# Layer 0's softmax behind the first products, its sums in the tail, and earlier transposes around layer 1's attention

### What is the reference?

```python
# layer 0: 5 sampled keys per query and head, at learned positions, interpolated
w0, w1 = (1.0 - dx)[..., None], dx[..., None]
sk = 0.5 * (w0 * _gather_pad0(Kh, i0) + w1 * _gather_pad0(Kh, i1))
sv = 0.5 * (w0 * _gather_pad0(Vh, i0) + w1 * _gather_pad0(Vh, i1))
scores = jnp.einsum('bhqd,bhqkd->bhqk', Qh / math.sqrt(HD), sk)
attn = jax.nn.softmax(scores, axis=-1)
ctx = jnp.einsum('bhqk,bhqkd->bhqd', attn, sv)
...
x = x + _L0_xattn_ref(ctx_1024, ctx_1024, _layernorm(x), mask, ...)   # ends with @ Wo.T + bo
x = x + _L0_ffn_ref(_layernorm(x), ...)                               # quantised gated FFN
x = x + _L1_xattn_ref(_layernorm(x), ctx_1024, ...)                   # plain attention, 77 keys
x = x + _L1_ffn_ref(_layernorm(x), ...)                               # 8 experts, top 2
```

### What does the change do?

Layer 0: the tables' second side holds the difference of the two neighbours, so that scores and weights each lose a subtraction. In VectorE's program the batch 0 softmax stands behind a unit's first product and sum, no longer ahead of it, and its exponent on ScalarE moves from q = 1 to q = 3. All of batch 0's context sums follow the last unit, and two groups of warming matmuls go. The bias `bo` is added to the residual by GpSimd, not by rank-1 matmuls on TensorE. ScalarE copies the first context ahead of the last exponent.

Layer 1: the waits of the warming matmuls on `var_done` go, the query projection is cut into parts of 1, 3 and 4 tiles, the residual add and statistics of the first half stand two units earlier, and `values(1)` is cut in two around the transposes and gate logits.

```diff
+        Q1_PARTS = (((3, 5, 0, 1), (4, 7, 1, 4)), ((5, 7, 4, 8),))
...
 project0:    -start=False, stop=True
              +start=(t % 4 == 0), stop=True
...
-                if u == NK:
-                    pe.wait_ge(wsel_in_s, 16)
-                    keep_warm(5, identb[:], warm, 3)
-                if u == NK + 1:
-                    keep_warm(3, identb[:], warm, 3)
-                if u == len(UNITS) - 2:
-                    pe.wait_ge(t8_sb, 2)
-                    pe.wait_ge(val_done, 1)
-                    context_sum_T(0)
-            for q in (1, 2, 3):
+            pe.wait_ge(wsel_in_s, 16)
+            pe.wait_ge(t8_sb, 2)
+            for q in range(QT):
                 pe.wait_ge(val_done, q + 1)
                 ins = context_sum_T(q)
             ins.then_inc(cT_ps, 1)
-            for c in range(2):
-                mm(bank(2 + c).rearrange("p (t d) -> p t d", d=D), acc[0:1, 0:P], f2("bo")[0:1, :].unsqueeze(1).broadcast_to([1, 4, D]),
-                   start=True, stop=False, skip_group_check=True)
+            keep_warm(2, identb[:], warm, 3)
             project0(0)
...
-            keep_warm(8, identb[:], warm)
-            pe.wait_ge(var_done, 5)
-            keep_warm(6, identb[:], warm)
-            pe.wait_ge(var_done, 6)
-            keep_warm(3, identb[:], warm)
+            keep_warm(7, identb[:], warm)
...
                 rows_to_T(2, c, 6)
+                if c == 0:
+                    keep_warm(2, identb[:], warm)
                 pe.wait_ge(xT_sb, 4 + c + 1)
                 if c == 1:
-                    pe.wait_ge(q_sb, 3)
-                mm(bank(7), f2("wq1"), xT[:, c * 512:c * 512 + 512], start=True, stop=True).then_inc(q_ps, 1)
+                    pe.wait_ge(q_sb, 4)
+                for n, b, t0, t1 in Q1_PARTS[c]:
+                    mm(ps[:, b, (t0 - 4 * c) * P:(t1 - 4 * c) * P], f2("wq1"), xT[:, t0 * P:t1 * P],
+                       start=True, stop=True, skip_group_check=True).then_inc(q_ps, 1)
...
-            pe.wait_ge(xres1, 1)
-            values(1)
...
             pe.wait_ge(s_read, HT)
-            pe.wait_ge(pT_sb, 2 * HT)
             rows_to_T(3, 0, 1)
+            pe.wait_ge(xres1, 1)
+            values(1, 0, 2)
             logits(0)
+            values(1, 2, 4)
             hidden(0)
...
 softmax_start:
-                link(v.tensor_tensor(a0, qb[:, :, :, :, 1], qb[:, :, :, :, 0], ALU.subtract))
-                link(v.tensor_tensor(a0, a0, dxb, ALU.mult))
+                link(v.tensor_tensor(a0, qb[:, :, :, :, 1], dxb, ALU.mult))
...
 softmax_end:
-                link(v.tensor_tensor(a0, a1, s1.unsqueeze(2).broadcast_to([P, q1 - q0, NK, H]), ALU.mult))
...
-                link(v.tensor_tensor(wa[:, :, :, :, 1], a0, dxb, ALU.mult))
-                v.tensor_tensor(wa[:, :, :, :, 0], a0, wa[:, :, :, :, 1], ALU.subtract).then_inc(wab_done, 1)
+                link(v.tensor_tensor(wa[:, :, :, :, 0], a1, s1.unsqueeze(2).broadcast_to([P, q1 - q0, NK, H]), ALU.mult))
+                v.tensor_tensor(wa[:, :, :, :, 1], wa[:, :, :, :, 0], dxb, ALU.mult).then_inc(wab_done, 1)
...
-                    if u == NK and q == 0:
-                        softmax_start(0, 0, QT)
-                    if u == NK + 1 and q == 0:
-                        softmax_end(0, 0, QT, 1)
                     if q % 2:
                         score_part(u, q - 1)
+                    if u == NK and q == 1:
+                        softmax_start(0, 0, QT)
+                    if u == NK + 1 and q == 1:
+                        softmax_end(0, 0, QT, 1)
...
-                if u == HT // 2 + 5:
+                if u == HT // 2 + 3:
                     add_half(0)
                     row_stats(0)
-                if u == HT // 2 + 6:
+                if u == HT // 2 + 4:
                     normed(3, 0)
-            values_copy(1)
...
             split_x(0)
+            values_copy(1)
             gate_start(0)
...
 ScalarE:
-                    if u == NK and q == 1:
+                    if u == NK and q == 3:
                         exponent(1, 0, QT)
...
+            context_copy(0)
             exponent(3, 2, QT)
-            context_copy(0)
...
 GpSimd, ahead of weigh:
+            pool.wait_ge(xn_done, 2)
+            pool.wait_ge(p2_in, 16)
+            for t in range(0, NT, 2):
+                ins = g.tensor_tensor(xr[:, t:t + 2, :], xr[:, t:t + 2, :], f2("bo").unsqueeze(1).broadcast_to([P, 2, D]), ALU.add)
+            ins.then_inc(xres, 1)
...
 constants:
+    coef[:, 1] -= coef[:, 0]
```

More of the change, by code:

```diff
@@ L129, in build @@
         prod = sb("prod", [P, 4, 256])
-        qab = sb("qab", [P, QT, NK, H, 2])
+        qab = sb("qab", [P, B, QT, NK, H, 2])
         sc = sb("sc", [P, 2, QT, NK, H])
@@ L216, in build @@
             sem(n) for n in ("peaked", "xq_act", "gq_dve", "sig_done", "sig_q", "uq_act"))
-        pq_dve, pq_act, rt_act, rq_dve, yr_ps = (
-            sem(n) for n in ("pq_dve", "pq_act", "rt_act", "rq_dve", "yr_ps"))
+        pq_dve, pq_act, rt_act, rq_dve, yr_ps, xres = (
+            sem(n) for n in ("pq_dve", "pq_act", "rt_act", "rq_dve", "yr_ps", "xres"))
         s_ps, s_read, p_exp, v1_one = (sem(n) for n in ("s_ps", "s_read", "p_exp", "v1_one"))
@@ L470, in project0 @@
                     ins = mm(ps[:, 2 + t // 4, (t % 4) * P:(t % 4) * P + P], xT[:, t * P:t * P + P], f2("wo"),
-                             start=False, stop=True, skip_group_check=True)
+                             start=(t % 4 == 0), stop=True, skip_group_check=True)
                 ins.then_inc(o_ps, 1)
@@ L628, in probs_T, with values @@
                     ins.then_inc(pT_ps, 1)
-            def values(b):
+            def values(b, g0=0, g1=4):
                 pe.wait_ge(v1_one, 1)
                 pe.wait_ge(pT_sb, 4 * QT * (b + 1))
-                for g in range(4):
+                for g in range(g0, g1):
                     n = 4 * b + g
@@ L677, in _ @@
                 if u + 3 == HT // 2:
-                    pe.wait_ge(q_sb, 4)
+                    pe.wait_ge(q_sb, 5)
                 if u + 3 < HT:
@@ L926, in score_part @@
                 dve.wait_ge(prod_done, n + 1)
-                v.tensor_reduce(qab[:, q:q + 2, k, :, :].rearrange("p q h s -> p q (h s)"),
+                v.tensor_reduce(qab[:, b, q:q + 2, k, :, :].rearrange("p q h s -> p q (h s)"),
                                 prod[:, n % 2 * 2:n % 2 * 2 + 2, :].rearrange("p q (n d) -> p q n d", d=HD), AX.X,
@@ L937, in softmax_start @@
                 settle()
-                a0, top, qb = sc[:, 0, q0:q1, :, :], sm[:, 0, q0:q1, :], qab[:, q0:q1, :, :, :]
-                link(v.tensor_tensor(a0, qb[:, :, :, :, 1], qb[:, :, :, :, 0], ALU.subtract))
-                link(v.tensor_tensor(a0, a0, dxb, ALU.mult))
+                a0, top, qb = sc[:, 0, q0:q1, :, :], sm[:, 0, q0:q1, :], qab[:, b, q0:q1, :, :, :]
+                link(v.tensor_tensor(a0, qb[:, :, :, :, 1], dxb, ALU.mult))
                 link(v.tensor_tensor(a0, a0, qb[:, :, :, :, 0], ALU.add))
@@ L1002, in add_rows @@
                                      xr[:, 4 * c:4 * c + 4, :], ALU.add))
+            dve.wait_ge(xres, 1)
             for c in range(2):
@@ L1453, in _ @@
                 copy_half(4, c, 6)
-                act.wait_ge(q_ps, 2 + c + 1)
-                s.mul(qT[:, c * 512:c * 512 + 512], bank(7), RSQ).then_inc(q_sb, 1)
+                for n, b, t0, t1 in Q1_PARTS[c]:
+                    act.wait_ge(q_ps, n)
+                    s.mul(qT[:, t0 * P:t1 * P], ps[:, b, (t0 - 4 * c) * P:(t1 - 4 * c) * P], RSQ).then_inc(q_sb, 1)
             def exp1(u):
```

### What does the profiler show before the change?

How to read it: one execution, slowest core, us unless ns; L and a number is a source line. 1 busy time by engine, 2 the same in 40 slices (tenths; PEclk the granted TensorE clock), 3 DMA queues, 4 the chain that set the end, 5 groups by cost and what they waited for, 6 DMA issues and landing times.

```text
span 336.7 us, 6292 instructions
## 1 busy us (share of the span) xinstructions
PE 293.4 (87%) x2477; PEld 216.4 (64%) x2477; DVE 258.7 (77%) x527; ACT 187.9 (56%) x305; POOL 125.2 (37%) x136
## 2 busy tenths in 40 slices
PE   7898889599969789648889999789899999899993
PEld 6674878499949534214548667378667776577772
DVE  3695799999598759988758977769799899864661
ACT  1267799477100157651039736467677885757750
POOL 2148699439801100000204634102268433535342
PEclk9997999979989999989999999979999999999998
DMA  6606337200000750000000000000000000010001
GB/s 211 238 2 165 78 120 230 53 2 4 2 0 3 271 228 0 2 0 0 1 0 2 0 3 0 2 0 1 0 2 0 0 3 0 0 34 0 0 0 31
DMA packets 9253, 14.21 MB, mean 42 GB/s; under 512 B 924, under 2 KB 8380, under 8 KB 8841
## 3 DMA queue, kind: packets, MB, share of 16 engines
q1 hardware_dynamic: 9224, 13.82, 12.9%
HBM read 13.21 MB, written 0.61 MB: 41 GB/s over the span
## 4 chain that ended last, share of the span: by engine, by line
DVE 35%; PE 34%; issue 13%; ACT 10%; POOL 6%; DMA 1%; POOLq 0%; DVEq 0%; ACTq 0%
PE ps L501 6%; DVE hidl L1245 5%; PE ps L616 3%; PE ps L462 3%; DVE gmx L1050 3%; PE ps L627 3%; POOL hidl L1658 3%; POOL yT L1679 2%; ACT work L1303 2%; DVE steps L868 2%; PE ps L372 2%; PE ps L640 2%; DVE xn L831 1%; DVE steps L1128 1%; PE ps L592 1%
## 5 line engine op out<-in xcount | busy, mean ns | idle before, releaser
L1499 ACT ACTIVATE steps<-ps,p 128x512 f32<-128x512 f32 x64 | 44.1, 694 | 19.7 <-PE ps L722 14.6
L1245 DVE TENSOR_TENSOR hidl<-steps,hidh 128x512 fp32r<-128x512 f32 x48 | 38.6, 827 | 17.4 <-ACT hidh L1303 17.1
L501 PE MATMUL ps<-tabs,steps 128*128 128x64 bf16 (+1 forms) x1200 | 45.1, 201 | 6.2 <-ACT steps L1366 5.7
L501 PEld LDWEIGHTS ps<-tabs,steps 128*128 128x128 bf16 x1200 | 44.1, 100 | 8.4 <-ACT steps L1366 6.5
L1658 POOL TENSOR_TENSOR hidl<-steps,hidh 128x512 fp32r<-128x512 f32 x16 | 20.6, 1290 | 62.2 <-DVE hidh L1239 62.2
L1303 ACT COPY work<-ps 77x512 f32<-77x512 f32 (+1 forms) x58 | 32.2, 583 | 20.7 <-PE ps L627 9.7
L1550 POOL TENSOR_TENSOR rstd<-var,mhalf 128x4 f32<-128x4 f32 x8 | 8.1, 1016 | 82.5 <-DVE var L825 82.4
L372 PE MATMUL ps<-wsel,identb 128*128 128x512 bf16 x110 | 28.2, 395 | 6.0 <-DVE gmx L1050 5.7
L1303 ACT COPY xT<-ps 128x512 f32<-128x512 f32 (+1 forms) x11 | 6.0, 545 | 42.3 <-PE ps L366 27.8
L743 PE MATMUL ps<-hidh,w2h 128*128 128x512 f32 x64 | 27.0, 423 | 1.7 <-POOL hidl L1658 0.7
L1366 ACT ACTIVATE steps<-work,p 128x1024 bf16<-128x1024 int8 x24 | 27.1, 1154 | 0.0
(11 more groups left out here) (229 smaller groups left out, 640.4 us busy)
## 6 DMA issues: line engine op xcount, KB each, us to landing
work<-in_w SPq DMA_DIRECT2D x2, 2048.0 KB, 10.2
work<-places SPq DMA_DIRECT2D x8, 240.0 KB, 3.9
p<-in_pack SPq DMA_DIRECT2D x1, 1184.0 KB, 10.4
work<-places SPq DMA_DIRECT2D x4, 192.0 KB, 4.3
sel<-in_sel SPq DMA_DIRECT2D x1, 640.0 KB, 8.1
work<-places SPq DMA_DIRECT2D x4, 160.0 KB, 2.4
p<-in_pack SPq DMA_DIRECT2D x1, 602.0 KB, 5.8
work<-places SPq DMA_DIRECT2D x4, 144.0 KB, 3.9
```

The costliest lines, as they stand in the source:

```text
L501: ins = mm(ps[:, 4 + q, (o * HO + h0) * 32:(o * HO + h1) * 32], steps[:, u % 2, t, o, q * P:q * P + P], tabs[:, b, part, at * 32:(at + h1 ...
L1245: v.tensor_tensor(hidl[:, n % 2, j, :], hid[:, j, :], hidh[:, n % 2, j, :].bitcast(F32), ALU.subtract).then_inc(hid_l, 1)
L1499: s.activation(hid[:, j, :], bank(3 + m % 4 if m % 4 < 3 else 0), ACT.Gelu, bias=f2("b1")[:, e * EJ + j:e * EJ + j + 1]).then_inc(h_sb, 1)
```

### How long did it take before?

| | before |
|---|---|
| median of 3 | 339.24 us (337.58 to 339.95) |
| profiled execution | 338.47 us, span 336.7 us |
| granted TensorE clock, mean | 0.97 |
| TensorE busy | 293.4 us (87%) |
| VectorE busy | 258.7 us (77%) |
| ScalarE busy | 187.9 us (56%) |
| GpSimd busy | 125.2 us (37%) |

### Did it help?

New time over old: 0.9707, so faster.

The changed kernel takes 329.13 us (median of 4, 328.58 to 330.17) against 339.6 us beside it (median of 4): ratio 0.9707, 95% interval 0.9659 to 0.9755. That is 10.5 us less, by the interval 8.3 to 11.6 us. The forecast was 331.3 us, with a range of 328.0 to 336.0.

A forecast was written before the change was run, and what follows sets the result against it. No engine was taken to bound the whole kernel; three stretches of handoffs between TensorE, VectorE and ScalarE set the end. 4.2 + 2.8 + 1.4 = 8.4 us, less a little for unseen waits, gave 331.3 us, range 328.0 to 336.0.

The forecast's parts named there:

- 4.2 us in layer 0: Layer 0's sampled attention: sums of tiles 4 and 5, at 100.01 us before, can start an estimated 4.2 us sooner.
- unseen waits: Whole kernel: a little taken off the 8.4 us sum for waits the forecast did not see, giving 331.3 us.
- ScalarE's 4.40 us wait for the softmax: Layer 0: ScalarE idles 4.40 us for the softmax subtraction, holding back step tiles; putting softmax behind a product shortens this.
- the bias addition on GpSimd: Layer 0: the bias add on GpSimd falls into that engine's idle time.
- The second term: Before layer 1's scores: transposes not behind warming matmuls save 2.1 us, projecting one query tile first perhaps 0.7: 2.8 us.
- The third term: Before the experts: half the 3.79 us value products follow the transposes; gate exponent and value copies leave 1.4 us.
- The way in which the time was to end on the other side: TensorE's granted clock drops around sums and scores, warming matmuls gone and sums packed into the tail: near 343 us.

The follow-up runs named there:

- its third: The kernel before, unchanged, profiled a third time to see whether the clock dip at 25 to 30 us comes by chance; 337.45 us.

### Why was the prediction right, and where its terms were off?

The time, 329.13 us, lies in the range, and the direction was right. The forecast was a sum of three terms: 4.2 us in layer 0, 2.8 us ahead of layer 1's scores and 1.4 us ahead of the experts, less a little for unseen waits.

The main cause is layer 0, as forecast: with layer 0's part alone the kernel took 332.31 us against 338.96, ratio 0.9817. Layer 0 runs in ten units, one for each batch and sampled key, and in the traces the way from the last product of unit 3 (the fourth of the ten) to the second addition of attention rows fell from 57.9 us to 53.6 in that kernel and 54.25 in the whole, 3.7 to 4.3 us against the forecast 4.2. Two edits make most of it, on VectorE's own path. The first context sum no longer stands ahead of the last unit: put back, the kernel took 332.15 us, and VectorE waited the old 2.77 us for the last products. And the subtractions went: put back, the kernel took 331.27 us, and dropped alone they made the kernel before 0.7% faster (0.993). These two prices do not add. Dropping the subtractions alone, with the sum still ahead of the last unit, shortened the way by 2.7 us (57.9 to 55.20); moving the sum alone was not run.

A third share is one that the forecast did not name. Timeline of the kernel before, 84 to 115 us:

```profile
97.35 0.34 ACT L1370 ACTIVATE sc<-sc 128x160 f32<-128x160 f32 x1 [5.04 <-DVE sc L943]
97.59 0.57 ACT L1303 COPY xT<-ps 128x512 f32<-128x512 f32 x1
98.21 2.01 PE L470 MATMUL ps<-p,xT 128*128 128x128 f32 x8 [2.87 <-ACT xT L1303]
...
112.06 0.69 DVE L1001 TENSOR_TENSOR xr<-ps,xr 128x512 f32<-128x512 f32 x1 [0.96 <-PE ps L470]
```

ScalarE's copy of the first context stood behind the last exponent, which waited for VectorE, and so TensorE's projection started at 98.21 us and its program ended late: VectorE waited for it ahead of the second addition of attention rows, 0.88 to 1.33 us in the six profiles with the old copy order and the bias matmuls, and not at all in the five without. The way from the first to the second addition fell from between 6.08 and 6.54 us to 5.11 or 5.12, so about 1.0 us of layer 0's gain lies here. Copy order, bias matmuls and clock changed together in all these runs, so which of them carries it stays open.

The forecast listed ScalarE's 4.40 us wait for the softmax as the first of the waits that the change shortens. That step failed, though the sum did not count the wait as a whole. The wait mostly moved: in the changed kernel ScalarE waits 3.15 us for TensorE's products there and 0.62 us for the softmax. And it cost next to nothing: with the softmax back ahead of the product, ScalarE idled 4.62 us and TensorE 4.83 us, and the kernel took 329.69 us against 329.13. Those times alone would not settle it, as the intervals of their ratios to the kernel before overlap (0.9718 to 0.9788, and 0.9659 to 0.9755), but in the trace the new place is worth only 0.0 to 0.6 us: VectorE's own queue sets the pace of the units, and the waiting engines catch up behind it. That 4.2 us came out so near is thus in part luck: a wait that it leaned on was worth next to nothing, and a share of about 1.0 us that it did not name came in.

The forecast also put the bias addition on GpSimd at nothing, since it falls into that engine's idle time. Beside it an addition of the softmax on VectorE (128x320) took 0.90 us in all five profiles with the bias addition, and 0.49 us in the six without, in which GpSimd was idle at that time. So the bias addition cost VectorE, the full engine, about 0.4 us.

The second term, 2.8 us for the transposes that no longer wait for warming matmuls and the first query tile that goes ahead, was 2.94 us in the traces (8.38 to 5.44 us), the same alone and in the whole. Alone, this part took 334.6 us, ratio 0.9889.

The third term was mis-sized: 1.4 us was forecast for the divided value products, and 0.52 us to the table load and 0.31 us behind it was measured, 0.83 us in all; alone, the part could not be measured in the time (ratio 1.0015, 0.9989 to 1.0041, which leaves at most 0.4 us; why the trace shows more stays open). The forecast named the reason and gave it too little: the value copies on VectorE now precede the gate, so ScalarE waits 5.77 us for the gate's logits instead of 1.82, although the experts' first products start 221.23 - 211.77 = 9.46 us sooner, of which 8.02 us had been gained ahead of layer 1's first scores.

The way in which the time was to end on the other side, a lower clock around the sums and the scores, did not come. Around the scores the granted clock was 1.00 from 156 to 172 us in all eleven profiles. Around the sums it went the other way: from 98 to 101 us the granted clock was 0.55 to 0.73, a mean of its two levels of 1.2 and 2.4 GHz, in all six profiles with the old layer 0 tail (the copy behind the exponent, the bias matmuls), and 1.00 in the five without. The eight projection matmuls ahead of the sums of tiles 4 and 5 took 2.01 us before and 1.16 after, these sums 5.46 and 4.73. What exactly lifts it was not isolated. Before, an idle 2.87 us precedes the projection, but with the subtractions dropped alone the idle time was only 1.37 us and the clock fell all the same, and with the sum put back an idle 2.40 us ahead of the sums did not bring a fall.

The measured 10.5 us is more than the forecast 8.3 (339.6 - 331.3) and more than the 7.45 us that the changed stretches show, 8.1 without a wait for a transfer in the changed kernel's layer 0. A dip of the clock at 25 to 30 us cost the profiled execution of before 1.95 us ahead of any change; it came in three of eleven profiles, with old and with new tables, so it is taken as chance. Whether such dips make up the rest of the medians' difference stays open, since of the clock of the timed executions only the mean over the whole span is on record; the interval's near end, 8.3 us, is close to what the traces account for.

### What carries over to other kernels?

Ask of a wait who is full beside it: a 4.6 us wait of two engines was nearly free while VectorE was full (24.55 of 27 us), and a 2.5 us sum in TensorE's program was not, because it made VectorE itself wait. Find the full engine of a stretch and take operations from it, or what makes it idle; reordering its own operations for the others' sake brought 0.0 to 0.6 us here. And look at what holds an engine's program back behind it: a copy placed behind a waiting exponent left TensorE idle for 2.87 us. Before two traces are compared end to end, compare a stretch that no edit touched: here one differed by 1.95 us.

### What did the runs show of the hardware?

The granted clock of the same instructions differs from execution to execution: between 25 and 30 us it was 0.66, 0.77 and 0.81 in three profiles and 1.00 in eight, and the first product of the units came at 35.07 to 36.23 us instead of 33.07 to 33.48. TensorE had waited 0.83 us ahead of these matmuls in the kernel before's first profile, with the dip, and 0.82 us in its third, without one, so that wait does not tell them apart.

The Trainium skill, "TensorE: Matmul & The Clock Gate", section "What's actually happening", gives the array's clock two states, 1.2 and 2.4 GHz. The trace agrees, with the same bf16 matmuls of 512 columns starting 0.43 us apart in the first profile of before (27.24, 27.67, 28.09) and 0.22 us apart in that of the changed kernel (26.68, 26.90, 27.11). The same section of the Trainium skill calls the number of matmuls that a kernel runs at the lower state at its start run-variable; here the state differed between executions 25 us into the kernel.
